# Expert layer 1 of a four-layer kernel: resident weights addressed by column, and answers scattered into token order

## What was changed

- The weights of all eight experts (8 x 1028 columns) are loaded once, after the transposes at the head of layer 1's cross attention, into one region `R["w"]`. `tile_e` now holds the expert's first column in it.
- TensorE, ScalarE and VectorE each read `tile_e` into a register for every tile. TensorE's W2 and ScalarE's bias are addressed by that register; W1's 512 columns are copied by VectorE into one of two fixed buffers (`wexp`).
- Gathered tiles go into a ring of eight instead of four.
- Each answer tile is scattered by GpSimd with the same `row_i` into `sorted_out`, in token order; unused rows go to rows behind the tokens. At the end SyncE reads the 1024 rows back in two plain DMAs, in place of the eight gathers.
- `centre_weights` (two reductions and two subtractions over weights of layer 2) moves from after `places1` to before the bias addition of the two-token attention, and `add_biases(1)` from before the tiles to after the fourth answer.

The diff, without the passing of the new DRAM tensor `sorted_out` (ROWS_OUT rows of 128):

```diff
@@ -294,6 +294,8 @@
         chosen = [D["back"][:, n * 1024:(n + 1) * 1024] for n in range(2)]
         W0 = [wexp[:, 0, :], wexp[:, 1, :], D["w"][:, 0:1028], D["w"][:, 1028:2056]]
         Z = take(dict(lane=1024, which=2 * 24 * 8, off=24, row=24, at=16, first=16))
+        R = take(dict(past_M=12032, xin=8 * P, xe=2 * P, h=2 * 512, y=4 * P, gap=608, w=8 * 1028))
+        back1 = M["s"][:, 0:NT * P]
         lane_of = Z["lane"].bitcast(BF16).rearrange("p (n c) -> p n c", c=P)
         place_of = Z["which"].bitcast(BF16).rearrange("p (n k j) -> p n k j", k=2, j=24)
 
@@ -724,23 +726,17 @@
 
             def queues1():
 
-                def weights(j):
-                    e = sp.value_load(tile_e[0:1, j:j + 1], min_val=0, max_val=7)
-                    src = experts[1].rearrange("e p n -> p e n")[:, bass.ds(e, 1), :]
-                    sp.dma_start(W0[j % 4].unsqueeze(1), src).then_inc(w0_in[j % 4], 16)
-
+                sp.wait_ge(x_xTp, 2 * B)
+                for e in range(8):
+                    sp.dma_start(R["w"][:, e * 1028:(e + 1) * 1028], experts[1][e]).then_inc(w0_in[e % 4], 16)
                 sp.wait_ge(m_xn, 2 + B)
                 sp.dma_start(tokens_in[0:B * S, :].rearrange("(t p) d -> p t d", p=P),
                              r_res[:, :].rearrange("p (t d) -> p t d", d=P)).then_inc(sent, 16)
-                sp.wait_ge(tiles_ok, 1)
-                for j in range(4):
-                    weights(j)
-                for j in range(TILES1):
-                    if j + 4 < TILES1:
-                        sp.wait_ge(d_O, AFTER0 + j + 1)
-                        weights(j + 4)
-                    sp.wait_ge(d_y, HELD0 + j + 1)
-                    sp.dma_start(answers[j * P:(j + 1) * P, :], D["y"][:, j % 4 * P:(j % 4 + 1) * P]).then_inc(d_stored[j % 4], 16)
+                for side in range(4):
+                    sp.wait_ge(d_back[side], BACK0 + 16 * len(range(side, TILES1, 4)))
+                for b in range(B):
+                    sp.dma_start(back1[:, b * S:(b + 1) * S].rearrange("p (t d) -> p t d", d=P),
+                                 sorted_out[b * S:(b + 1) * S, :].rearrange("(t p) d -> p t d", p=P)).then_inc(d_stored[b], 16)
 
             queues1()
             for l in range(2, 4):
@@ -895,23 +891,27 @@
             def queues1():
 
                 def fetch(j):
+                    if j >= 8:
+                        pool.wait_ge(d_T, AFTER0 + j - 7)
                     if j >= 4:
-                        pool.wait_ge(d_T, AFTER0 + j - 3)
-                    pool.indirect_dma_start(D["xin"][:, j % 4 * P:(j % 4 + 1) * P], None, tokens_in,
+                        pool.wait_ge(q_in[j % 4], 16 * (j // 4))
+                    pool.indirect_dma_start(R["xin"][:, j % 8 * P:(j % 8 + 1) * P], None, tokens_in,
                                             bass.IndirectOffsetOnAxis(ap=row_i[:, j:j + 1], axis=0)).then_inc(q_in[j % 4], 16)
+
+                def deliver(j):
+                    pool.wait_ge(d_y, HELD0 + j + 1)
+                    pool.indirect_dma_start(sorted_out, bass.IndirectOffsetOnAxis(ap=row_i[:, j:j + 1], axis=0),
+                                            R["y"][:, j % 4 * P:(j % 4 + 1) * P], None).then_inc(d_back[j % 4], 16)
 
                 pool.wait_ge(cleared, 16)
                 pool.wait_ge(sent, 16)
                 pool.wait_ge(slots_ok, 2)
-                for j in range(4):
+                for j in range(8):
                     fetch(j)
-                for j in range(4, TILES1):
-                    fetch(j)
-                for side in range(4):
-                    pool.wait_ge(d_stored[side], STORED0 + 16 * len(range(side, TILES1, 4)))
-                for t in range(NT):
-                    pool.indirect_dma_start(D["back"][:, t * P:(t + 1) * P], None, answers,
-                                            bass.IndirectOffsetOnAxis(ap=slot_i[:, t:t + 1], axis=0)).then_inc(d_back[t // TB], 16)
+                for j in range(TILES1):
+                    deliver(j)
+                    if j + 8 < TILES1:
+                        fetch(j + 8)
 
             def router_norm3():
 
@@ -1236,15 +1236,18 @@
             def experts1():
 
                 turned_gates(1)
+                for side in range(4):
+                    act.wait_ge(w0_in[side], 16 * (E0 // 4 + 2))
+                act.wait_ge(tiles_ok, 1)
                 for j in range(TILES1):
-                    act.wait_ge(w0_in[j % 4], 16 * (E0 // 4 + j // 4 + 1))
+                    at = act.value_load(tile_e[0:1, j:j + 1], min_val=0, max_val=7 * 1028)
                     if j >= 2:
                         act.wait_ge(d_O, AFTER0 + j - 1)
                     act.wait_ge(d_H, AFTER0 + j + 1)
                     for c in range(4):
-                        last = act.activation(D["h"][:, j % 2 * BANK + c * P:j % 2 * BANK + (c + 1) * P],
+                        last = act.activation(R["h"][:, j % 2 * BANK + c * P:j % 2 * BANK + (c + 1) * P],
                                               bank(2 + j % 2, c * P, (c + 1) * P), ACT.Relu,
-                                              bias=W0[j % 4][:, 1024 + c:1025 + c])
+                                              bias=R["w"][:, bass.ds(at + (1024 + c), 1)])
                     last.then_inc(d_h, 1)
 
             def norms3():
@@ -1668,7 +1671,7 @@
                                       src.rearrange("p (t e) -> p t e", e=E_),
                                       w("m3_gate_b").unsqueeze(1).broadcast_to([P, NT, E_]), ALU.add).then_inc(lg_ok, 1)
                 else:
-                    dve.tensor_copy(logits[:, 0:NT * E_], src).then_inc(lg_ok, 1)
+                    dve.tensor_copy(M["gb"][:, 0:NT * E_], src).then_inc(lg_ok, 1)
 
             def moe_input(l):
                 held_in(dve, 4)
@@ -1686,6 +1689,7 @@
                 moments(x_res, a_stat)
                 dve.wait_ge(a_rstd, SELF_AT[1] + 1)
                 scaled(r_res, x_res, done=h0_ok)
+                centre_weights()
                 for b in range(B):
                     dve.wait_ge(qkv_ps, (b + 1) * TB)
                     raw = psum[:, b * TB * BANK:(b + 1) * TB * BANK].rearrange("p (t n) -> p t n", n=BANK)[:, :, 0:384]
@@ -1862,36 +1866,41 @@
                 step.then(dve.tensor_tensor(past, ended.unsqueeze(1).broadcast_to([P, 24, 8]),
                                             w("r_tile").unsqueeze(2).broadcast_to([P, 24, 8]), ALU.is_le))
                 step.then(dve.tensor_reduce(small[:, 2, 0:24], past, AX_X, ALU.add))
-                dve.tensor_scalar(tile_e[:, 0:24], small[:, 2, 0:24], 7.0, None, ALU.min).then_inc(tiles_ok, 1)
+                dve.tensor_scalar(tile_e[:, 0:24], small[:, 2, 0:24], 7.0, 1028.0, ALU.min, ALU.mult).then_inc(tiles_ok, 1)
 
             def experts1():
 
                 def features(j):
-                    dve.wait_ge(d_T, AFTER0 + j + 1)
+                    at = dve.value_load(tile_e[0:1, j:j + 1], min_val=0, max_val=7 * 1028)
                     if j >= 2:
                         dve.wait_ge(d_H, AFTER0 + j - 1)
-                    dve.tensor_copy(D["xe"][:, j % 2 * P:(j % 2 + 1) * P], bank(j % 2, 0, P)).then_inc(d_xe, 1)
+                    dve.tensor_copy(wexp[:, j % 2, 0:BANK], R["w"][:, bass.ds(at, BANK)])
+                    dve.wait_ge(d_T, AFTER0 + j + 1)
+                    dve.tensor_copy(R["xe"][:, j % 2 * P:(j % 2 + 1) * P], bank(j % 2, 0, P)).then_inc(d_xe, 1)
 
                 def answer(j):
                     dve.wait_ge(d_O, AFTER0 + j + 1)
                     if j >= 4:
-                        dve.wait_ge(d_stored[j % 4], STORED0 + 16 * (j // 4))
-                    dve.tensor_copy(D["y"][:, j % 4 * P:(j % 4 + 1) * P], bank(4 + j % 2, 0, P)).then_inc(d_y, 1)
+                        dve.wait_ge(d_back[j % 4], BACK0 + 16 * (j // 4))
+                    dve.tensor_copy(R["y"][:, j % 4 * P:(j % 4 + 1) * P], bank(4 + j % 2, 0, P)).then_inc(d_y, 1)
 
                 places1()
-                centre_weights()
-                dve.wait_ge(sent, 16)
-                add_biases(1)
+                dve.wait_ge(tiles_ok, 1)
+                for side in range(4):
+                    dve.wait_ge(w0_in[side], 16 * (E0 // 4 + 2))
                 features(0)
                 features(1)
                 for j in range(TILES1):
                     if j + 2 < TILES1:
                         features(j + 2)
                     answer(j)
+                    if j == 3:
+                        dve.wait_ge(sent, 16)
+                        add_biases(1)
                 for b in range(B):
                     r_ = r_res[:, b * S:(b + 1) * S]
-                    dve.wait_ge(d_back[b], BACK0 + 16 * TB)
-                    step.then(dve.tensor_tensor(r_, r_, D["back"][:, b * S:(b + 1) * S], ALU.add))
+                    dve.wait_ge(d_stored[b], STORED0 + 16)
+                    step.then(dve.tensor_tensor(r_, r_, back1[:, b * S:(b + 1) * S], ALU.add))
 
             def add_biases(l):
```

(29 more changed lines are left out.)

## The program it belongs to

```python
def _moe(x, Wg, W1, b1, W2, b2):          # E = 8 experts, D = 128, DF = 512
    xf = x.reshape(S * B, D)
    logits = xf @ Wg.T
    idx = jnp.argmax(logits, axis=-1)     # one expert for each token
    out = jnp.zeros_like(xf)
    for e in range(E):
        m = (idx == e)[:, None].astype(xf.dtype)
        h = jax.nn.relu(xf @ W1[e] + b1[e])
        out = out + m * (h @ W2[e] + b2[e])
    return out.reshape(S, B, D)
```

## Where the time went without the edit

| what | us |
|---|---|
| time, median of 3 (lowest to highest) | 1104.27 (1103.77 to 1107.19) |
| the profiled execution: its own time / its span | 1102.12 / 1100.3 |
| busy in the span: PE, PEld, DVE, ACT, POOL | 876.0, 602.6, 580.0, 410.2, 246.1 |
| first product with W1 of the 15 tiles begins | 448.12 |
| last answer copied (start) | 487.52 |
| start to start of the products with W1 of successive tiles: shortest / most of the others | 1.9 / 2.6 to 2.9 |
| TensorE waiting for expert weights before those products (9 waits on `wexp` and `arena`) | 5.1 |
| granted TensorE clock, 423 to 448 / 448 to 488 / 488 to 504 (tenths of full speed: 5.0 / 9.3 / 8.2) | 0.50 / 0.93 / 0.82 |
| DMA share of 16 engines, 448 to 488 | 0.67 |

### Its profile

One profiled execution on the slowest core, in us unless ns is written; L12 is line 12 of the kernel. 1 busy time (PEld: TensorE's weight loads), 2 busy tenths in 40 slices (PEclk: granted clock), 3 DMA queues, 4 the chain that ended last, 5 costly groups with the idle time before them and its releaser, 6 DMA issues. The chain is left out here.

```text
span 1100.3 us, 14878 instructions
## 1 busy us (share of the span) xinstructions
PE 876.0 (80%) x5297; PEld 602.6 (55%) x5302; DVE 580.0 (53%) x1265; ACT 410.2 (37%) x763; POOL 246.1 (22%) x281
## 2 busy tenths in 40 slices
PE   6895989838974653785769689997899978689998
PEld 4673445428972533664359522332466666557776
DVE  5784535446556556316667577771444548522111
ACT  3340535633241200242433327665322234343443
POOL 0543300100043203415645413100000004310110
PEclk9996869959986965796879959999899989978999
DMA  7005231053610000650000234100001100001111
GB/s 322 1 20 125 73 89 25 2 227 87 164 47 10 1 0 20 210 153 17 1 1 2 82 62 130 46 2 1 14 30 43 53 1 1 1 0 37 34 31 35
DMA packets 35135, 60.51 MB, mean 55 GB/s; under 512 B 3904, under 2 KB 26496, under 8 KB 34672
## 3 DMA queue, kind: packets, MB, share of 16 engines
q1 hardware_dynamic: 33824, 57.12, 17.1%
q0 software_dynamic: 1248, 2.56, 0.8%
HBM read 50.10 MB, written 10.35 MB: 55 GB/s over the span
## 5 line engine op out<-in xcount | busy, mean ns | idle before, releaser
L1590 DVE TENSOR_REDUCE arena<-psum 128x2 f32<-128x1024 f32 (+3 forms) x128 | 127.1, 1020 | 78.3 <-PE psum L2288 49.4
L1103 ACT ACTIVATE arena<-psum 128x512 f32<-128x512 f32 (+3 forms) x256 | 115.9, 516 | 83.5 <-PE psum L2301 47.5
L2568 PE MATMUL psum<-xT_all,wexp 128*128 128x512 f32 x272 | 124.3, 602 | 0.9 <-ACT arena L1204 0.6
L2285 PE MATMUL psum<-arena 72*128 72x512 bf16 (+3 forms) x256 | 82.5, 394 | 25.1 <-DMA arena<-parts_q 12.2
L782 POOL TENSOR_TENSOR rstd<-var,held 128x8 f32<-128x8 f32 (+3 forms) x22 | 46.1, 2105 | 250.3 <-DVE var L1345 229.2
L2213 PE MATMUL psum<-values_out_all,arena 128*128 128x128 f32 x560 | 76.4, 283 | 26.3 <-ACT arena L1067 26.0
L857 POOL TENSOR_TENSOR arena<-arena,small 128x616 f32<-128x616 f32 x56 | 68.0, 1217 | 124.2 <-DVE small L1522 124.0
L1955 DVE SCALAR_TENSOR_TENSOR x_res<-psum,arena,x_res 128x128 f32<-128x128 f32 x136 | 38.3, 344 | 101.6 <-PE psum L2583 101.5
L2213 PEld LDWEIGHTS psum<-values_out_all,arena 128*128 128x128 f32 x560 | 67.1, 192 | 36.1 <-ACT arena L1067 34.7
L2298 PE MATMUL psum<-arena 75*128 75x512 bf16 (+3 forms) x256 | 75.7, 360 | 6.6 <-DMA arena<-arena 5.0
L1054 ACT ACTIVATE arena<-arena 128x616 f32<-128x616 f32 x56 | 40.1, 717 | 107.3 <-DVE arena L1518 107.3
(11 more groups left out here) (339 smaller groups left out, 1544.1 us busy)
## 6 DMA issues: line engine op xcount, KB each, us to landing
wexp<-experts SPq DMA_DIRECT2D x24, 514.0 KB, 3.7
arena<-experts SPq DMA_DIRECT2D x15, 514.0 KB, 4.0
parts_k<-wexp SPq DMA_DIRECT2D x12, 384.0 KB, 2.9
arena<-parts_k SPq DMA_DIRECT2D x48, 96.0 KB
arena<-parts_q SPq DMA_DIRECT2D x48, 96.0 KB
arena<-rows SPq DMA_DIRECT2D x8, 512.0 KB, 7.8
wexp<-experts SPq DMA_DIRECT2D x9, 384.0 KB, 3.1
held<-packed SPq DMA_DIRECT2D x1, 2375.0 KB, 15.7
```

What stands on the lines that cost most here:

```text
L1103: act.activation(p_self[:, n % 2, kt % 2, j, lo:S], bank(t_bank("keys", c, k), lo, S), ACT.Exp, scale=DS ** -0.5).then_inc(ut_ok, 1)
L1590: dve.tensor_reduce(top[:, x % 2, qt, j:j + 2], src, AX_X, ALU.max, negate=True).then_inc(us_ok, 1)
L2285: last = mm(bank(first + n, 0, W), q_ring[0:ROWS, x % 4, j + n, qt * P:(qt + 1) * P], k_ring[0:ROWS, x % 4, j + n, 0:W], start=True, stop= ...
L2568: mm(bank(c, 0, BANK), wexp[:, side, c * P:(c + 1) * P], xT_all[:, b * S:(b + 1) * S], start=True, stop=True).then_inc(h_ps, 1)
```

## Expected

Layer 1's tiles were taken as paced by TensorE and late weight loads, the answers' return as pure latency before layer 2. Savings 2.6 + 1 + 8.4 = 12 us, 10 counted, gave 1094.5 us, range 1085 to 1102.

## On the chip

The edit saved 1.5% of the run time.

The changed kernel takes 1089.2 us (median of 4, 1088.03 to 1089.4) against 1105.73 us of the kernel before (median of 4): a ratio of 0.985, interval 0.982 to 0.987, or 16.5 us less. Two more sets of runs of the changed kernel gave 0.9854 and 0.9857. The profiled execution took 1088.03 us, its span is 1086.0.

The account below looks back on a forecast made before the run.

Parts of the forecast that it names:

- The start: Before layer 1's first tile: centring moves into a 7.38 us gap, first product begins near 445.5 instead of 448.12, saving 2.6 us.
- The tiles: Layer 1's fifteen tiles: weight waits go, each tile gains a register read, pitch 2.5 us instead of 2.6, gaining 1 us.
- loads that arrive late: Layer 1's tiles: paced by TensorE and late weight loads; pitch 2.6 us, against 1.9 at shortest without a weight wait.
- The return: Last answer copy to end of second add: 8.3 us instead of 16.7, saving 8.4, all counting; about 2 us slack left.
- The strongest way to a slower time: Tiles: register reads drain TensorE's queue, 1.6 us each, pitch 3.5, scatters queue behind gathers, 1108 us; slower overall given 0.09.
- waits that I don't see: Whole sum: of the 12 us saved by start, tiles and return, only 10 counted, allowing for unseen waits.

Follow-up runs that it names:

- the fastest run: The changed kernel with 21 products without use filling TensorE's idle stretches before and at the first tiles: 1086.01 us, ratio 0.9826.

## Looking back

### Why the prediction was right

The forecast was 1094.5 us, in a range of 1085 to 1102, and faster with a chance of 0.86. Measured were 1089.2 us. The direction and the range hold. The forecast time is 5.3 us too high. The sum had 12 us, of which 10 were counted; 17.8 came in layer 1, and of the 5.8 us between them the tiles have 4.5.

**The main cause** of the 16.5 us is that three stretches of the path through layer 1's experts became shorter: the return of the answers from 16.7 to 7.4 us, the fifteen tiles from 39.4 to 33.9, and the way to the first tile by 3.0. The return is the largest: alone on the kernel before, it cut that stretch to 7.2 us and the time from 1103.8 to 1095.9.

**The start** was forecast as 2.6 us: the centring of layer 2's weights moves into a gap of 7.38 us, and the second gathered tile, transposed at 445.8, limits then. It was 3.0, and both steps were right: with centring and bias addition put back, the first product waited 4.58 us for VectorE, came 4.3 us later, and the kernel took 1092.8 us. That the number came out is partly luck. The first product stands behind that transposition in TensorE's order, so with the tile at 445.8 it couldn't begin at 445.5 but at 446.1, a saving of 2.0; with the moves made and the weights streamed again it was 1.9 (33.6 to 31.7). The rest came from something that the prediction doesn't have: without weight loads beside it the second gather was there sooner, 2.5 to 3.1 us from issue to transposition with resident weights (in five profiles looked at), 4.1 to 4.2 with streamed ones (in all four), and the gathers as a whole landed after 2.6 us instead of 4.6.

**The tiles** are the term that was mis-sized. The prediction let the waits for weights go but charged about 0.6 us a tile for TensorE's register read, a pitch of 2.5 us and a gain of 1 us. Measured was a pitch of 1.93 to 1.97 and a gain of 5.5, about the 5.1 us that TensorE had waited for weights. The price of the read was nearly right, and charging it in full was the mistake: with four reads a tile the pitch was 3.52 us, so a further read costs 0.52, but the first one adds only 0.03 to 0.07 us, because it is done while products sent before it still run. A price read off SyncE, which had nothing else to do, was added to an engine with nearly two microseconds of work queued ahead.

**What the waits were** the prediction left at "loads that arrive late". They were late because a ring of four buffers lets SyncE ask for a load only two tiles ahead: 0.8 us for its register read and the issue and 4.6 us for the load (median of the 15) are 5.4 us, or 2.7 a tile, which is the pitch that was measured. With weights streamed into a ring of four again, without register reads and the copy of W1 and with all else as in the changed kernel, the tiles took 41.1 us, about 1.7 of them by a fall of the clock; streamed into a ring of eight, 32.8 us, and the kernel 1088.0 us, the same as with resident weights. So it was the depth of the ring, and neither the bandwidth (287 GB/s were moved with the ring of eight, 225 before) nor the number of bytes. In the time of the kernel residence brought nothing that a deeper ring doesn't: the 1.1 to 1.6 us that it wins before the first product are lost about again in the tiles, 0.9 of them since three products and not two run at the low clock after the earlier start.

**The return** was forecast at 8.3 us, a saving of 8.4, and measured at 7.4, a saving of 9.3. That all of it counts was right: TensorE's wait for layer 2's keys fell from 10.93 to 1.65 us, where 2 had been foreseen, and with the old return put back it was 10.64 again and the kernel took 1093.1 us. It also means that this path has little more to give there.

**The strongest way to a slower time** was register reads that drain TensorE's queue, for a pitch of 3.5 us and 1108 us. It exists, but for four reads a tile and not for one: then the pitch is 3.52 us and the kernel takes 1108.5, 0.4% more than before. That the two numbers agree is chance; they were forecast for a single read of 1.6 us.

**What was counted off**: of 12 us the prediction kept 10 "for waits that I don't see". One such wait was there, 0.91 us for the bias addition in the seventh tile. Of 17.8 us gained in layer 1, 16.5 show in the timed medians. The profiles give back 4.3 us in layers 2 and 3, where the same instructions took 596 to 601 us in 14 profiles, with a lower granted clock where the longer ones lose time (0.78 against 0.89 over 47 us of the pair compared here). The profiled execution of before, 1102.1 us, was also faster than the four timed beside the changed kernel (1103.8 to 1108.0); how much of the 4.3 is due to that isn't shown.

### What to carry to other kernels

Before loading everything once, ask whether the loads are late by bandwidth or by depth: compare a load's time from issue to landing, in the loaded stretch itself (4.6 us here, where the median of the whole program says 3.7), with the time of the tiles by which it is asked for ahead. A register read costs what is left of it after the work that is queued on its engine; one was free beside 1.9 us of products, four were not. The way back through DRAM was paid one transfer after another, stores, then eight gathers, 16.7 us in all, so let the scatter do the reordering tile by tile while the tiles still run, and leave one plain read for the end.

### What the runs showed of the hardware

- A further value read into a register on TensorE costs 0.52 us when it is exposed (three more a tile: pitch 3.52 us against 1.97); VectorE idles 0.45 to 0.47 us for one in each tile.
- An indirect DMA of 128 rows holds GpSimd for 0.94 to 1.0 us, and the next starts 0.30 us later, so gathers and scatters together go at 1.25 to 1.3 us each. With 30 of them that is 38 us, longer than the 33 us of the tiles; that it is the next limit is likely from the last scatter, 1.0 us late in the fastest run, and not tested.
- A gather of 128 rows landed 2.5 to 2.6 us after its issue (medians of 15) when no weight loads ran beside it, and 4.5 to 5.3 us when they did.
- Loads of 514 KB asked for two tiles ahead landed after 4.6 us (median, ring of four) and moved 225 GB/s with the rest; with up to eight buffers they took 5.8 us each and the queues moved 287 GB/s.
- The granted clock was 0.50 from 423 to 448 with TensorE busy 68% of the time in pieces. With its idle stretches filled by 21 products without use it was 0.93, and the first products took 1.06 us instead of 1.91. With ten fillers instead of 21 idle stretches of 0.90 to 2.30 us were left, and the clock was back at its low level for the first tiles. The Trainium skill, "TensorE: Matmul & The Clock Gate", section "HAM oscillation — how this bites in real kernels", has TensorE's waits as what makes the clock fall in a loop; the trace agrees for these stretches.
- The same layer 2 and 3 work took 596 to 601 us in 14 profiles, in three groups about 2 us apart; in the two pairs looked at, the longer one had the lower granted clock where it lost time (0.82 against 1.00, 0.78 against 0.89).
